# Ten groups of signs instead of four made during the projection of x, and the bias constant of layer norm 1 added to each block's result

## The chip, the cores and the metric

The kernel runs on 1 core of one Trainium2 chip. The metric is the device time of one execution in microseconds (us), lower is better. A core has five engines that run side by side, each through its own queue in order: TensorE (PE, matmuls; PEld is its weight load), VectorE (DVE), ScalarE (ACT), GpSimd (POOL) and SyncE (SP, here only a queue that issues DMAs). They wait for each other through semaphores. DMAs are issued by SP and by ACT.

## The reference

One graph attention layer with a feed-forward part, N = 8192 nodes of 512 features, F = 64, a dense random 0/1 adjacency matrix `adj` of 8192 x 8192 int32 (256 MB, read once):

```python
h = _layernorm(x, ln1_g, ln1_b)
Wh = h @ W                                   # 8192 x 64
f_src = Wh @ a[:F_OUT, 0]
f_dst = Wh @ a[F_OUT:, 0]
e = f_src[:, None] + f_dst[None, :]
e = jnp.where(e >= 0, e, ALPHA * e)
att = jax.nn.softmax(jnp.where(adj > 0, e, MASK_VAL), axis=1)
h_prime = att @ Wh
attn_out = h_prime @ fc_w.T + fc_b
x = x + attn_out
h2 = _layernorm(x, ln2_g, ln2_b)
m = jax.nn.gelu(h2 @ fc1_w.T + fc1_b, approximate=False)
m = m @ fc2_w.T + fc2_b
return x + m
```

`exp(leaky(f_src_i + f_dst_j))` is a product of a factor of i and a factor of j on either side of the sign of `f_src_i + f_dst_j`. So the kernel never makes the 8192 x 8192 scores. It makes two byte masks, "edge and sum positive" and "edge and sum negative", and multiplies each with a table of 8192 rows (`uv`: Wh times the factor of j, split into three bf16 parts).

## The kernel before, in words

**Projection of x (0 to about 97 us).** 16 pieces of 512 rows of x come by DMA into four buffers. For each piece PE transposes (L713), ACT moves the transpose to `xT` (L529), PE projects it (L731), DVE makes the statistics (L950, L956), POOL the inverse deviation (L470, L472), and DVE keeps the result (`keep_wh`, L989 to L994): a product with the inverse deviation, then the constant row `crow` that comes from ln1's bias is added to the 64 columns of Wh (`whs`) and to the two columns of f_src and f_dst (`sd_tab`).

**Blocks.** 16 blocks n of 512 target nodes follow. For each, 16 pieces of adj of 1 MB (512 KB by SP, 512 KB by ACT; the first 20 pieces by other splits) are loaded, turned into bytes by ACT (`to_bytes`, L592), transposed by DVE (`turn_piece`, L1046). A piece is 1/16 of the block. A *group* b is 1/16 of the block's sources. Its signs are made of four chunks k: DVE makes the first (`own_signs`, L1056, one compare each), ACT the rest (`take_signs`, L602), from a row of f_src that was broadcast to `srows`. DVE then makes the two masks of the group (L1070, L1072) and PE multiplies both with `uv` (`attend`, 32 matmuls, L788 and L790). `act_chunks` says how the four chunks are shared, two and two as a rule.

**Slots.** Each engine goes through 16 slots j per block in an order written out in `slot`. In slot j ACT makes the signs of group j + 3 and the bytes of piece j + 6, DVE makes the masks of group j + 2 and turns piece j + 5, PE attends to group j. The second half of the layer for block n - 1 and n - 2 (fc, layer norm 2, fc1, gelu, fc2) lies between them. Block 1 is the first in which fc and fc1 run, and it also loads and splits fc1's and fc2's weights (`load_w`, 16 DMAs of 256 KB).

**The first pieces.** Pieces 0 to 19 (4 of them of block 1) have places of their own in memory that later holds weights and h; pieces from 20 on go through `adj_ring`, two places, and piece q is asked for when piece q - 2 has become bytes. All DMAs for pieces 0 to 19 are issued by SP in the order of its queue. Four small DMAs (`s_rows_of`, L373) store the column f_src to memory in packets of 16 bytes, so that it can be read back as rows (`snat`, L377, and `srows`, L328). PE waits for `snat` before group 8 of block 0.

**Early signs.** In pieces 11 to 14 of the projection the signs of groups 0 to 3 of block 0 are made already (`EARLY_SIGNS`; L549 on ACT). For them the first quarter of f_src is stored (L362) at piece 8 of SP's loop and read back at its piece 10.

Of the kernel before, what the change touches and what calls it, by code (L numbers as in the profile page):

```python
# [24 lines left out]
F32 = mybir.dt.float32  # L25
# [12 lines left out]
P = 128  # L38
# [26 lines left out]
def gat_layer(nc, x, adj, columns, fc_wT, fc_b, fc1_wT, fc2_wT, fc2_b, out):  # L65
# [19 lines left out]
    EARLY_SIGNS = {11: 0, 12: 1, 13: 2, 14: 3}  # L85
# [12 lines left out]
    def act_chunks(n, b):  # L98


        return range(1 if n and b in (3, 4, 5) else 2, 4)

    EV = 14
# [4 lines left out]
    with ExitStack() as ctx:  # L108
# [12 lines left out]
        with ExitStack() as staged:  # L121
            staged.enter_context(nc.sbuf_tensor("below_staged", [P, 12288], F32))
            adj_last = staged.enter_context(nc.sbuf_tensor("adj_last", [P, 4, 2048], I32))
        with ExitStack() as raw:
# [7 lines left out]
        w1h = sb("w1h", [P, KC, HID], F32R)  # L132
        uv = sb("uv", [P, NT, 2 * PART], BF16)
# [20 lines left out]
        wh_scaled = sb("wh_scaled", [P, 2, 4, F + 2], F32)  # L154
# [59 lines left out]
        crow = srows[:, 1, 128:194]  # L214
# [12 lines left out]
        sbm = signs[:, :, :].bitcast(FP8).rearrange("p c (i k) -> p c i k", k=4)  # L227
        sbi = signs[:, :, :].bitcast(I8).rearrange("p c (i k) -> p c i k", k=4)
        sbu = signs[:, :, :].bitcast(U8).rearrange("p c (i k) -> p c i k", k=4)
# [14 lines left out]
        wh_step = sem("wh_step")  # L244
# [56 lines left out]
        def _(sp):  # L301
# [29 lines left out]
            def s_rows_of(q, b0, b1):  # L331

                return s_dram[0:1, QC * q + P * b0:QC * q + P * b1].rearrange("a (b p k) -> (a p) b k", p=Q, k=4), \
                    s_tab[Q * q:Q * q + Q, 4 * b0:4 * b1].rearrange("p (b k) -> p b k", k=4)

# [18 lines left out]
            for b in range(4, NBL):  # L354
# [1014 lines left out]
```

## Time and profile before

| | us |
|---|---|
| median of 3 runs | 1680.4 (1678.6 to 1683.07) |
| the profiled execution's own time | 1674.66 |
| span of its profile | 1672.9 |
| PE busy | 1621.9 (97%) |
| DVE busy | 1257.4 (75%) |
| ACT busy | 1187.7 (71%) |

Times below are counted from the span's start. Busy is time in which an engine worked on an instruction; matmuls are pipelined, so PE counts as busy while one is under way. "Idle before" names what ended the wait. The DMA share is the mean busy share of the 16 DMA engines; their packets overlap a little, so full is read as about 1.06.

### The profile page before, as it was taken

The numbers are of one execution on the slowest core, as the hardware profiler recorded it, in microseconds if no ns is written. First come the engines' busy times: TensorE is split into PE (matmuls) and PEld (weight loads), VectorE is DVE, ScalarE is ACT, GpSimd is POOL, SyncE is SP. The second block draws the span as 40 slices with busy tenths as digits, with TensorE's granted clock in tenths as the row PEclk, the third lists the DMA queues.
The fourth block names the chain that finished last, engine by engine and source line by source line (L and its number), as shares of the span: only waits on it lengthen the run. The fifth ranks groups of instructions, "written<-read, shape, count | busy, mean of one in ns | idle before, by whom it ended". The sixth has DMA issues, their size and how long they took to land.

```text
span 1672.9 us, 34510 instructions
## 1 busy us (share of the span) xinstructions
PE 1621.9 (97%) x14153; PEld 1494.8 (89%) x14153; DVE 1257.4 (75%) x2383; ACT 1187.7 (71%) x1514; POOL 69.6 (4%) x169
## 2 busy tenths in 40 slices
PE   9977889999999999999999999999999999999988
PEld 9956879999999999999999999999999999999977
DVE  7789888786777777786777777786777778786642
ACT  3679888777777777777777777777777777777222
POOL 1200000000000000000000000000000000000000
PEclk9998999999999999999999999999999999999999
DMA  9999998889888888988888889888888889987010
GB/s 236 263 247 237 247 250 210 195 200 214 206 208 206 203 202 211 200 197 213 207 206 206 204 199 214 200 197 213 205 209 204 203 199 214 203 195 188 25 38 26
DMA packets 175501, 330.49 MB, mean 198 GB/s; under 512 B 21168, under 2 KB 21360, under 8 KB 173296
## 3 DMA queue, kind: packets, MB, share of 16 engines
q1 hardware_dynamic: 106992, 202.43, 49.1%
q10 hardware_dynamic: 68352, 125.86, 33.7%
q8 instruction: 111, 1.82, 0.5%
q14 instruction: 46, 0.38, 0.1%
HBM read 311.41 MB, written 16.81 MB: 196 GB/s over the span
## 4 chain that ended last, share of the span: by engine, by line
PE 89%; DMA 4%; ACT 4%; DVE 2%; issue 1%; SPq 0%; ACTq 0%; POOL 0%; POOLq 0%; DVEq 0%
PE acc L788 19%; PE acc L790 19%; PE turn L832 7%; PE turn L834 7%; PE turn L833 7%; PE rowp L845 7%; PE rowp L844 7%; PE rowp L843 7%; DMA adj_ring<-in_adj 3%; PE rowp L731 2%; ACT byte_ring L592 2%; PE turn L821 2%; PE turn L713 1%; PE turn L811 1%; DMA work<-in_x 1%
## 5 line engine op out<-in xcount | busy, mean ns | idle before, releaser
L788 PE MATMUL acc<-uv,edges 128*128 128x195 bf16 x4096 | 736.3, 250 | 21.9 <-DVE edges L1072 18.1
L790 PE MATMUL acc<-uv,signs 128*128 128x195 bf16 x4096 | 734.2, 250 | 0.0
L788 PEld LDWEIGHTS acc<-uv,edges 128*128 128x128 fp8e4 x4096 | 405.2, 99 | 86.5 <-issue 64.7
L592 ACT ACTIVATE byte_ring<-adj_ring 128x2048 int8<-128x2048 int32 x238 | 451.9, 1899 | 36.0 <-DVE edges L1046 21.3
L602 ACT ACTIVATE signs<-srows,sd_tab 128x512 int8<-128x512 f32 x549 | 433.3, 869 | 20.6 <-PE acc L790 20.6
L790 PEld LDWEIGHTS acc<-uv,signs 128*128 128x128 fp8e4 x4096 | 404.1, 99 | 0.7
L633 ACT ACTIVATE m_f<-turn,c 128x256 f32<-128x256 f32 x256 | 121.1, 473 | 359.0 <-PE turn L834 359.0
L832 PE MATMUL turn<-h,w1h 128*128 128x256 f32 x1024 | 302.3, 295 | 1.9 <-DVE h L1169 1.9
L834 PE MATMUL turn<-h,w1l 128*128 128x256 f32 x1024 | 288.7, 282 | 0.0
L833 PE MATMUL turn<-h,w1h 128*128 128x256 f32 x1024 | 288.6, 282 | 0.0
L1174 DVE TENSOR_TENSOR m_l<-m_f,m_h 128x256 fp32r<-128x256 f32 x256 | 107.6, 421 | 178.4 <-ACT m_h L634 178.4
L1056 DVE TENSOR_SCALAR signs<-srows,nd_tab 128x512 uint8<-128x512 f32 x467 | 216.3, 514 | 23.4 <-PE acc L790 23.3
L845 PE MATMUL rowp<-w2h,m_l 128*128 128x512 f32 x512 | 202.4, 395 | 0.0
L843 PE MATMUL rowp<-w2h,m_h 128*128 128x512 f32 x512 | 201.2, 393 | 1.2 <-DVE m_l L1174 1.1
L844 PE MATMUL rowp<-w2l,m_h 128*128 128x512 f32 x512 | 201.8, 394 | 0.0
L832 PEld LDWEIGHTS turn<-h,w1h 128*128 128x128 f32 x1024 | 194.4, 190 | 6.8 <-DVE h L1169 2.5
L833 PEld LDWEIGHTS turn<-h,w1h 128*128 128x128 f32 x1024 | 194.9, 190 | 4.1
L834 PEld LDWEIGHTS turn<-h,w1l 128*128 128x128 f32 x1024 | 194.4, 190 | 0.0
L1072 DVE SCALAR_TENSOR_TENSOR edges<-edges,signs 128x512 uint32<-128x512 uint32 x256 | 177.1, 692 | 8.8
L1046 DVE STREAM_TRANSPOSE edges<-byte_ring 128x512 uint32<-128x512 uint32 x256 | 172.1, 691 | 11.7 <-ACT byte_ring L592 8.5
L1070 DVE SCALAR_TENSOR_TENSOR signs<-edges,signs 128x512 uint32<-128x512 uint32 x256 | 171.2, 669 | 2.2
L1169 DVE TENSOR_TENSOR h<-turn,h 128x512 fp32r<-128x512 f32 x60 | 41.5, 692 | 108.2 <-ACT h L627 108.2
(125 smaller groups left out, 1496.9 us busy)
## 6 DMA issues: line engine op xcount, KB each, us to landing
adj_ring<-in_adj SPq DMA_DIRECT2D x480, 256.0 KB, 4.1
adj_ring<-in_adj ACTq DMA_DIRECT2D x472, 256.0 KB, 5.3
xnext<-in_x SPq DMA_DIRECT2D x32, 512.0 KB, 7.4
out_rows<-xrows SPq DMA_DIRECT2D x32, 512.0 KB, 5.7
adj_ring<-in_x SPq DMA_DIRECT2D x28, 256.0 KB, 10.1
uv<-in_adj SPq DMA_DIRECT2D x24, 256.0 KB, 11.4
adj_more<-in_adj SPq DMA_DIRECT2D x24, 256.0 KB, 13.9
adj_last<-in_adj SPq DMA_DIRECT2D x24, 256.0 KB, 13.2
```

Of the source, the lines that this page charges most:

```text
L592: act.activation(byte_ring[:, i % BYTES, :].bitcast(I8), adj_at(16 * n + i), ACT.Sign, scale=-1.0, bias=0.5)\
L602: last = act.activation(sbi[:, b % CR, :, k], srows[:, n % 2, :], ACT.Sign, bias=d_tab[:, 4 * b + k:4 * b + k + 1])
L788: pe.matmul(acc[:, s, 0:PART], eb[:, (b // 4) % 2, b % 4, P * s:P * s + P, k], uv[:, c, 0:PART], start=(c == 0), stop=(c == NT - 1), skip_ ...
L790: mm = pe.matmul(acc[:, s, PART:2 * PART], sbm[:, b % CR, P * s:P * s + P, k], uv[:, c, PART:2 * PART], start=False, stop=(c == NT - 1), s ...
L832: pe.matmul(to[:, 0:256], w, h2h[:, p, c, :], start=(c == 0), stop=False)
L833: pe.matmul(to[:, 0:256], w, h2l[:, p, c, :], start=False, stop=False)
L834: mm = pe.matmul(to[:, 0:256], wl, h2h[:, p, c, :], start=False, stop=(c == KC - 1))
L843: pe.matmul(rowp[:, t, :], hi, w2h[:, h, :], start=(h == 0), stop=False)
L844: pe.matmul(rowp[:, t, :], hi, w2l[:, h, :], start=False, stop=False)
L845: mm = pe.matmul(rowp[:, t, :], lo, w2h[:, h, :], start=False, stop=(h == HC - 1))
L1056: last = dve.tensor_scalar(sbu[:, b % CR, :, k], srows[:, n % 2, :], nd_tab[:, 4 * b + k:4 * b + k + 1], float(EDGE_BYTE), ALU.is_lt, ALU. ...
L1072: dve.scalar_tensor_tensor(e, e, EDGE_WORD, sg, ALU.bitwise_and, ALU.bitwise_xor).then_inc(mask_step, 1)
```

## The change

- The signs of groups 0 to 9 of block 0 are made in pieces 8 to 14 of the projection, groups 4 to 9 into a new buffer `sign_more`. It lies where xnext, m_h, m_l, hcat and hT are later, so `load_x(0, 0)` now waits until six groups have been attended to.
- Of groups 2, 3, 5, 6, 8, 9 DVE makes three chunks and ACT one; of groups 10 to 15 of block 0 and groups 0 to 2 of block 1 DVE makes one and ACT three.
- `keep_wh` only multiplies, straight from PSUM: two instructions instead of three. The constant is added to f_src and f_dst for 16 tiles at once after every fourth piece (`keep_sd`). For Wh it is added to the finished attention result of each block, one DVE instruction more in `attention_rows`.
- The first quarter of f_src is stored and read back by ACT's queue, in pieces 5 and 6. The four later stores stand behind pieces 12 to 15 in SP's queue, and wait for `sd_ready`.

```diff
-    EARLY_SIGNS = {11: 0, 12: 1, 13: 2, 14: 3}
+    EARLY_SIGNS = {8: (0,), 9: (1,), 10: (2, 3), 11: (4,), 12: (5, 6), 13: (7,), 14: (8, 9)}
+    SIGNED = 10
...
-        return range(1 if n and b in (3, 4, 5) else 2, 4)
+        if n == 0 and b < SIGNED:
+            return range(3 if b in (2, 3, 5, 6, 8, 9) else 2, 4)
+        return range(1 if n == 0 or n == 1 and b < 3 or b in (3, 4, 5) else 2, 4)
...
+        def signs_free(q):
+
+            return q - 7 if q < SIGNED + CR else q + 1 - CR
...
-                if b == 8:
-
-                    sp.wait_ge(wh_ready, 4)
-                    sp.dma_start(*s_rows_of(0, 0, 4)).then_inc(first_s_stored, 16)
-                if b == 10:
-                    sp.wait_ge(first_s_stored, 16)
-                    load_srows(0)
...
             sp.wait_ge(wh_ready, NBL)
+            for i in range(12, EARLY + RING):
+                load_early(i)
+            sp.wait_ge(sd_ready, 4)
             for q in range(4):
                 sp.dma_start(*s_rows_of(q, 0 if q else 4, 16)).then_inc(s_stored, 16)
-            for i in range(12, EARLY + RING):
-                load_early(i)
             sp.wait_ge(s_stored, 64)
...
+            sp.wait_ge(masks_used, 6)
             load_x(0, 0)
...
+                    if b == 5 and k == 0:
+
+                        act.wait_ge(sd_ready, 1)
+                        act.dma_start(*s_rows_of(0, 0, 4)).then_inc(first_s_stored, 16)
+                    if b == 6 and k == 3:
+                        act.wait_ge(first_s_stored, 16)
+                        act.dma_start(srows[:, 0, :], s_dram[0:1, 0:512].to_broadcast([P, 512])).then_inc(srow_landed, 16)
...
-                if not (last and j >= 13 or n == 0 and j < 1):
+                if not (last and j >= 13 or 16 * n + j + 3 < SIGNED):
                     take_signs(n + (j + 3) // 16, (j + 3) % 16)
...
-                dve.tensor_tensor(wh_scaled[:, u % 2], got, rstd[:, u % 2, :].unsqueeze(2).to_broadcast([P, 4, F + 2]), ALU.mult)\
-                   .then_inc(wh_step, 1)
-                dve.wait_ge(wh_step, b + 1)
-                dve.tensor_tensor(whs[:, bass.ds(4 * b, 4), :], wh_scaled[:, u % 2, :, 0:F],
-                                  crow[:, 0:F].unsqueeze(1).to_broadcast([P, 4, F]), ALU.add)
...
+                dve.tensor_tensor(whs[:, bass.ds(4 * b, 4), :], got[:, :, 0:F], each.to_broadcast([P, 4, F]), ALU.mult)
...
+            def keep_sd(st):
+
+                dve.wait_ge(wh_ready, 4 * st + 4)
+                tiles = sd_tab[:, :, 16 * st:16 * st + 16]
+                dve.tensor_tensor(tiles, tiles, crow[:, F:F + 2].unsqueeze(2).to_broadcast([P, 2, 16]), ALU.add)\
+                   .then_inc(sd_ready, 1)
...
+                    ev.did(dve.tensor_tensor(hp, hp, crow[:, 0:F].unsqueeze(1).to_broadcast([P, SUB, F]), ALU.add))
+                    ev.wait()
                     ev.did(dve.tensor_copy(hcat[:, :, 0:F], hp))
```

What stands in the queues now. DVE at the end of the projection, before (pieces 14 and 15; `own_signs` is L1056, `keep_wh` L989 to L994):

```order
L989 TENSOR_TENSOR wh_scaled<-rowp,rstd 128x264
L992 TENSOR_TENSOR whs<-wh_scaled,srows 128x256
L994 TENSOR_TENSOR sd_tab<-wh_scaled,srows 128x4x2
L1046 STREAM_TRANSPOSE edges<-byte_ring 128x4x4x32
L1056 TENSOR_SCALAR signs<-srows,nd_tab 128x512 x2
L989 TENSOR_TENSOR wh_scaled<-rowp,rstd 128x264
L992 TENSOR_TENSOR whs<-wh_scaled,srows 128x256
L994 TENSOR_TENSOR sd_tab<-wh_scaled,srows 128x4x2
L1253 TENSOR_REDUCE dmax<-sd_tab 128x1
```

and in the changed kernel (`own_signs` is L1083 there, `keep_wh` L1009 and L1010, the sum with the constant L1279):

```order
L1009 TENSOR_TENSOR whs<-rowp,rstd 128x256
L1010 TENSOR_TENSOR sd_tab<-rowp,rstd 128x4x2
L1073 STREAM_TRANSPOSE edges<-byte_ring 128x4x4x32
L1083 TENSOR_SCALAR sign_more<-srows,nd_tab 128x512 x6
L1009 TENSOR_TENSOR whs<-rowp,rstd 128x256
L1010 TENSOR_TENSOR sd_tab<-rowp,rstd 128x4x2
L1279 TENSOR_TENSOR sd_tab<-sd_tab,crow 128x2x16
L1284 TENSOR_REDUCE dmax<-sd_tab 128x1
```

Between the transpose and the last piece's `keep_wh` stand six compares instead of two, and one addition stands ahead of the maximum.

SP after the projection, before (L319 pieces of adj, L373 the four stores, L377 `snat`, L328 `srows`, L340 weights):

```order
L319 DMA adj_last<-in_adj 32x4x512 x8
L373 DMA f_src_rows<-sd_tab 32x12x4
L373 DMA f_src_rows<-sd_tab 32x16x4 x3
L319 DMA adj_last<-in_adj 32x4x512 x8
L319 DMA adj_ring<-in_adj 32x4x512 x8
L377 DMA m_f<-f_src_rows 64x128
L319 DMA adj_more<-in_adj 32x4x512 x8
L328 DMA srows<-f_src_rows 128x512
```

and in the changed kernel (L338 pieces of adj, L383 the stores, L385 `snat`, L347 `srows`):

```order
L338 DMA adj_last<-in_adj 32x4x512 x16
L338 DMA adj_ring<-in_adj 32x4x512 x8
L383 DMA f_src_rows<-sd_tab 32x12x4
L383 DMA f_src_rows<-sd_tab 32x16x4 x3
L385 DMA m_f<-f_src_rows 64x128
L338 DMA adj_more<-in_adj 32x4x512 x8
L347 DMA srows<-f_src_rows 128x512
```

The 16 DMAs of pieces 12 to 15 moved ahead of the stores, so that nothing stands between the stores and `snat`, which waits for their landing.

ACT in the first slots of block 0, before (L592 bytes, L602 signs, L579 parts of `uv`):

```order
L592 ACTIVATE byte_ring<-adj_more 128x2048
L602 ACTIVATE signs<-srows,sd_tab 128x512 x2
L592 ACTIVATE byte_ring<-adj_more 128x2048
L579 ACTIVATE uv<-work 128x16x65 x2
L602 ACTIVATE signs<-srows,sd_tab 128x512 x2
L592 ACTIVATE byte_ring<-adj_last 128x2048
```

and in the changed kernel (L612 bytes, L621 signs, L599 parts of `uv`):

```order
L612 ACTIVATE byte_ring<-adj_more 128x2048 x4
L599 ACTIVATE uv<-work 128x16x65 x2
L612 ACTIVATE byte_ring<-adj_last 128x2048 x2
L599 ACTIVATE uv<-work 128x16x65 x2
L612 ACTIVATE byte_ring<-adj_last 128x2048
L621 ACTIVATE signs<-srows,sd_tab 128x512 x3
```

Six times two chunks are gone from ACT's slots 1 to 6; from slot 7 on it makes three chunks a slot instead of two.

## Rows read from the trace of the kernel before

**Rows 1.** Busy time by stretch: stretch, us, engines, PE clock, DMA share, GB/s

```profile
12.00:92.00 80.00, 79.57 (x743) 79.23 (x740) 63.80 (x184) 45.95 (x77) 19.55 (x32) 1.00 1.03 256
98.00:177.00 79.00, 56.70 (x532) 50.12 (x530) 75.69 (x121) 67.31 (x64) 0.00 (x0) 0.91 1.03 243
177.00:228.00 51.00, 38.27 (x370) 36.13 (x370) 39.01 (x75) 42.45 (x45) 1.53 (x4) 0.90 1.02 246
...
300.00:1580.00 1280.00, 1280.00 (x11281) 1179.85 (x11279) 972.14 (x1798) 940.40 (x1188) 42.96 (x112) 1.00 0.85 200
```

**Rows 2.** The chain that ended last, 162 to 228 us: shares, then start, us, what

```profile
by line: DMA adj_ring<-in_adj 86.7%; ACT byte_ring L592 17.5%; issue 4.8%; ACT signs L602 3.9%; ACT w1h L615 2.4%; ACTq L517 1.7%; DVE h L1169 1.3%; ACT h L627 0.9%; PE turn L832 0.7%; ACT w2h L618 0.5%; PE turn L834 0.2%; PE turn L833 0.2%
...
162.84 14.93 DMA adj_ring<-in_adj
...
213.87 9.20 DMA adj_ring<-in_adj
...
227.39 0.39 PE turn L832
```

**Rows 3.** PE's waits, 177 to 228 us: us in total, times, longest

```profile
PE turn L811 <- ACT hT L622: 6.6, 1, 6.6
```

**Rows 4.** Busy time by stretch, at the four stores and after (columns of rows 1)

```profile
120.00:124.00 4.00, 0.00 (x0) 0.00 (x0) 1.80 (x4) 4.00 (x4) 0.00 (x0) 0.82 0.50 71
...
144.00:176.00 32.00, 23.89 (x251) 22.66 (x252) 31.55 (x57) 29.95 (x31) 0.00 (x0) 0.95 1.07 251
```

**Rows 5.** DVE in order of time: start, us, what, [idle before]

```profile
94.07 0.71 DVE L1046 STREAM_TRANSPOSE edges<-byte_ring 128x512 uint32<-128x512 uint32 x1 [3.11 <-ACT byte_ring L538]
94.70 0.87 DVE L1056 TENSOR_SCALAR signs<-srows,nd_tab 128x512 uint8<-128x512 f32 x2
95.46 0.42 DVE L989 TENSOR_TENSOR wh_scaled<-rowp,rstd 128x264 f32<-128x264 f32 x1
...
124.17 0.71 DVE L1046 STREAM_TRANSPOSE edges<-byte_ring 128x512 uint32<-128x512 uint32 x1 [1.71 <-ACT byte_ring L592]
...
177.05 1.97 DVE L1079 TENSOR_REDUCE work<-acc 128x130 f32<-128x390 f32 x4
```

**Rows 6.** ACT in order of time (columns of rows 5)

```profile
120.83 1.57 ACT L602 ACTIVATE signs<-srows,sd_tab 128x512 int8<-128x512 f32 x2
122.25 1.88 ACT L592 ACTIVATE byte_ring<-adj_more 128x2048 int8<-128x2048 int32 x1
...
177.79 1.91 ACT L592 ACTIVATE byte_ring<-adj_ring 128x2048 int8<-128x2048 int32 x1 [3.53 <-DMA adj_ring<-in_adj]
```

**Rows 7.** SP's queue in order of time: start, us of issuing, what

```profile
101.58 7.52 SPq L319 DMA_DIRECT2D adj_last<-in_adj  x8
109.14 9.89 SPq L373 DMA_DIRECT2D f_src_rows<-sd_tab  x4
...
129.59 8.19 SPq L319 DMA_DIRECT2D adj_more<-in_adj  x8
```

**Rows 8.** DMAs issued at 37.9, 116.7, 119.1, 152.3, 152.6, 179.7; last: us to landing

```profile
f_src_rows<-sd_tab SPq DMA_DIRECT2D x1, 2.0 KB, 13.8
...
f_src_rows<-sd_tab SPq DMA_DIRECT2D x1, 8.0 KB, 6.8
...
adj_last<-in_adj SPq DMA_DIRECT2D x1, 256.0 KB, 7.0
...
w_raw<-in_fc_wT SPq DMA_DIRECT2D x1, 256.0 KB, 19.0
...
adj_ring<-in_adj ACTq DMA_DIRECT2D x1, 256.0 KB, 9.0
...
adj_ring<-in_adj SPq DMA_DIRECT2D x1, 256.0 KB, 3.5
```

**Rows 9.** DVE in slot 3 of a later block, and after the last block

```profile
756.83 0.43 DVE L1174 TENSOR_TENSOR m_l<-m_f,m_h 128x256 fp32r<-128x256 f32 x1 [1.17 <-ACT m_h L634]
...
1588.74 0.42 DVE L1092 TENSOR_TENSOR work<-work,den 128x256 f32<-128x256 f32 x1
```

More of the change, by code:

```diff
@@ L132, in gat_layer @@
         w1h = sb("w1h", [P, KC, HID], F32R)
+        xnext = sb("xnext", [P, 2, D], F32)
+        m_h = sb("m_h", [P, 2, 256], F32R)
+        m_l = sb("m_l", [P, 2, 256], F32R)
+        hcat = sb("hcat", [P, SUB, P], F32R)
+        hT = sb("hT", [P, SUB * P], F32R)
         uv = sb("uv", [P, NT, 2 * PART], BF16)
@@ L243, in gat_layer @@
         rstd_ready = sem("rstd_ready")
-        wh_step = sem("wh_step")
+        sd_raw = sem("sd_raw")
+        sd_ready = sem("sd_ready")
         x_turned = sem("x_turned")
@@ L546, in early_sign @@
                     act.wait_ge(srow_landed, 16)
-                if k == 2:
-                    act.wait_ge(wh_ready, b + 1)
-                done = act.activation(sbi[:, b, :, k], srows[:, 0, :], ACT.Sign, bias=d_tab[:, 4 * b + k:4 * b + k + 1])
+                if k == act_chunks(0, b).start:
+                    act.wait_ge(sd_ready, b // 4 + 1)
+                done = act.activation(sign_bytes(b, I8)[:, :, k], srows[:, 0, :], ACT.Sign,
+                                      bias=d_tab[:, 4 * b + k:4 * b + k + 1])
                 if k == 3:
@@ L568, in _ @@
             early_bytes(3, 0, 1)
-            act.wait_ge(table_step, 5)
+            act.wait_ge(table_step, 7)
             act.activation(u_tab[:, :, 0], d_tab, ACT.Exp, bias=dmax[:, 2:3])
@@ L598, in take_signs @@
                     act.wait_ge(srow_landed, 16 * n + 16)
-                if not (16 * n + b < CR):
-                    act.wait_ge(masks_used, 16 * n + (b + 1 - CR))
+                act.wait_ge(masks_used, signs_free(16 * n + b))
                 for k in act_chunks(n, b):
-                    last = act.activation(sbi[:, b % CR, :, k], srows[:, n % 2, :], ACT.Sign,
+                    last = act.activation(sign_bytes(16 * n + b, I8)[:, :, k], srows[:, n % 2, :], ACT.Sign,
                                           bias=d_tab[:, 4 * b + k:4 * b + k + 1])
@@ L975, in _ @@
             dve.wait_ge(prep_sums, 1)
-            prep.did(dve.tensor_copy(crow, rowp[:, 0, 0:66]))
+            prep.did(dve.tensor_copy(crow[:], rowp[:, 0, 0:66]))
             for c in range(KC):
@@ L1049, in own_signs @@
             def own_signs(n, b):
-                if not (16 * n + b < CR):
-                    dve.wait_ge(masks_used, 16 * n + (b + 1 - CR))
+                if not (16 * n + b < SIGNED):
+                    dve.wait_ge(masks_used, signs_free(16 * n + b))
                 if b == 0:
@@ L1055, in own_signs @@
                 for k in range(act_chunks(n, b).start):
-                    last = dve.tensor_scalar(sbu[:, b % CR, :, k], srows[:, n % 2, :], nd_tab[:, 4 * b + k:4 * b + k + 1],
+                    last = dve.tensor_scalar(sign_bytes(16 * n + b, U8)[:, :, k], srows[:, n % 2, :], nd_tab[:, 4 * b + k:4 * b + k + 1],
                                              float(EDGE_BYTE), ALU.is_lt, ALU.mult)
@@ L1064, in masks @@
                 e = edges[:, st % 2, 512 * (b % 4):512 * (b % 4) + 512]
-                sg = signs[:, b % CR, :]
+                sg = sign_words(16 * n + b)
                 if b % 4 == 0:
@@ L1197, in slot @@
                     add_out(n - 2, 1)
-                if not (last and j >= 13 or n == 0 and j < 1):
+                if not (last and j >= 13 or 16 * n + j + 3 < SIGNED):
                     own_signs(n + (j + 3) // 16, (j + 3) % 16)
@@ L1241, in _ @@
                     turn_piece(0, EARLY_TURN[b])
-                if b in EARLY_SIGNS:
-                    own_signs(0, EARLY_SIGNS[b])
+                for early in EARLY_SIGNS.get(b, ()):
+                    own_signs(0, early)
                 if b == 1:
                     split_fc()
-                if b == 3:
-                    dve.wait_ge(wh_ready, 4)
-                    tab.did(dve.tensor_scalar(nd_tab[:, 0:16], d_tab[:, 0:16], -1.0, None, ALU.mult))
-                    tab.wait()
+                if b % 4 == 3 and b < 15:
+                    keep_sd(b // 4)
             dve.wait_ge(wh_ready, NBL)
+            tiles = sd_tab[:, :, 48:NT]
+            dve.tensor_tensor(tiles, tiles, crow[:, F:F + 2].unsqueeze(2).to_broadcast([P, 2, 16]), ALU.add)\
+               .then_inc(sd_ready, 1)
+            dve.wait_ge(sd_ready, 4)
             tab.did(dve.tensor_reduce(dmax[:, 0:1], d_tab, AX_X, ALU.max))
-            tab.did(dve.tensor_scalar(nd_tab[:, 16:NT], d_tab[:, 16:NT], -1.0, None, ALU.mult))
+            tab.did(dve.tensor_scalar(nd_tab[:, 48:NT], d_tab[:, 48:NT], -1.0, None, ALU.mult))
             dve.wait_ge(dmax_ready, 1)
```

44 lines of the change are left out of this document (24 added, 20 removed).

## The prediction, as it was put on record

> **What bounds the kernel now.** I read the busy time by stretch first [rows 1]. From 300 to 1580 us PE is busy for all of 1280 us and DMA is at 0.85: this part is PE's, and an edit elsewhere costs or saves nothing there unless it makes PE wait. The projection (12 to 92) is PE's too (79.57 of 80), and there the DMA engines are full (1.03). From 98 to 177, block 0, PE has only 56.70 of 79, while DVE has 75.69 and ACT 67.31. The change takes work from these two. But in both this stretch and the next, 177 to 228, the DMA share is 1.03 and 1.02, that is, full.
>
> So the second view is the chain of waits from 162 to 228 [rows 2]: 86.7% of it is the landing of pieces of adj in `adj_ring`, and it reaches PE only at 227.39. It says that the start of the long PE stretch is not set by DVE's and ACT's work in block 0 but by when piece 20 and the pieces behind it land. ACT was ready for piece 20 at 174.3 and stood 3.53 us for it until 177.79 [rows 6]. From there each piece is asked for when the one two before it is bytes, so a shift of piece 20 is a shift of all, and of PE at 227.39. PE itself stood 6.6 us at L811 in block 1 [rows 3]; that is spare time of PE, into which an earlier end of block 0 would fall.
>
> **The change part by part.** The sum is made against the profiled execution's 1674.66 us; the median of the runs is 1680.4, 5.7 above it, and I carry the difference over.
>
> *Projection, DVE and ACT.* `keep_wh` loses one of its three instructions, some 0.46 us a piece (start to start of L989 and the next in the order, nearly its duration of 0.42 [rows 5]). Two compares cost 0.76 to 0.95 us (94.70 to 95.46 [rows 5]). DVE has 63.80 of 80 in this stretch [rows 1], 16.2 us free; it gives back 16 x 0.46 = 7.4, and gets 24 - 8 = 16 compares more by piece 14, 16 x 0.43 = 6.9 us. These are even. Six compares at one piece run some 1.2 us over PE's 5.1 us a piece, but PE asks for a piece's result only a piece later, so I take 0 for PE. ACT gets 16 chunks where it had 8, 8 x 0.87 = 7 us, and had 34 us free [rows 1]: 0.
>
> *The end of the projection.* Here DVE waits 3.11 us for ACT's bytes, turns the piece, and only then makes the signs [rows 5]. Six compares stand there instead of two: 4 x 0.38 = 1.5 us. The shorter `keep_wh` gives 0.46 back, the added sum with its wait takes about 0.4. The tables of block 0 are 1.5 us late.
>
> *The first store and load on ACT's queue.* ACT issues the store at about 38.3 and wants it landed at 46.5. On SP's queue the same store took 13.8 us [rows 8], which would be 5.6 us too late. But there it stood behind SP's own loads: at 152.5 a load on SP's queue took 19.0 us to land and one of equal size on ACT's nearly empty queue 9.0 [rows 8]. With 9.0 as the upper bound the store lands at 47.3; I take no stall, with 0.8 as the other end. The Trainium skill says in "DMA: Bandwidth & Descriptors", section "Issuing engines are not separate DMA queues", that DMAs of all issuing engines interleave on the same 16 engines and that spreading them saves only the issuer's time. If that meant an equal landing, ACT would stand 5.6 us; rows 8 show 9.0 against 19.0, so that the place in the queue counts and the trace disagrees with that reading.
>
> *Block 0, DVE and ACT.* DVE loses the two compares of groups 4 to 9 (6 x 0.80 = 4.8 us) and one of two for groups 10 to 15 (2.4) and group 16 (0.4). Its waits for ACT at the start (1.71 and a smaller one of 0.65, 2.4 together [rows 5]) go, as ACT has nothing but bytes there. Less the late start of 1.5 this is 8.5 us. ACT loses 12 chunks (8.5 us at 0.71, half of 120.83 to 122.25 [rows 6]) and gets 6 back for groups 10 to 15 and 3 for 16 to 18 (6.4). With three chunks and a piece of bytes, 3 x 0.71 + 1.79 = 3.9 us a slot, ACT sets the pace from slot 7 on; I come to group 15's masks 6 us earlier. `snat` lands at about 144 as before (next part), so PE stands before group 8 until then; from 144 it needs 8 x 2.8 = 22.4 us and 1 to 2 more at half clock, and ends block 0 at 168 to 170 instead of 177.05 [rows 5]. So block 0 ends 7 to 8 us earlier, and ACT is ready for piece 20 at about 172 instead of 174.3.
>
> *What becomes of them.* Nothing, if piece 20 lands no sooner. Before piece 20 the queue carries a fixed load: pieces 12 to 19, eight weights, 20. The only slack in it is at the stores, where the share falls to 0.50 between 120 and 124, 0.57 x 4 = 2.3 us lost [rows 4]; from 144 to 176 it is 1.07. So the price of the change is decided by SP's order.
>
> *The four stores moved behind pieces 12 to 15.* The stretch after the stores now stands before pieces 16 to 19 instead of before 12 to 15, and it gets longer. Before: the stores' issue ends at 119.03 [rows 7], the next load is issued at once behind them and lands at 119.07 + 7.0 = 126.1 [rows 8], 7.0 us after. Now SP waits until the stores have landed (116.72 + 6.8 = 123.5, 4.5 us after their issue ended [rows 8]), issues `snat` (0.5), and then a load into an empty queue, which takes 3.5 us [rows 8]: 4.5 + 0.5 + 3.5 = 8.5, that is 1.4 us more. If the load takes 7.0 as before, it is 4.9 more. Against it, pieces 12 to 15 may pass at the pace that the queue had before the stores, 7.52 us for 8 loads, instead of 8.19 after them [rows 7]: 16 loads, 1.3 us. I take half of that: piece 20 lands 1.4 - 0.65 = 0.75 us later, bounds 0.1 and 4.9. The first floor can be lower still: -1.2, if the stores also drain in less time on that pace.
>
> *Group 18's third chunk on ACT.* It stands between the bytes of pieces 20 and 21, 0.7 us; part of it falls into waits for DMA. I take 0.4, bounds 0 and 0.7.
>
> *One DVE instruction more in every block.* 0.45 us (0.42 and the gap, as L1092 [rows 9]). In the middle blocks DVE next stands 1.17 us for ACT [rows 9] and PE never for DVE: 0, and 15 x 0.45 = 6.8 us if that cover were gone. After the last block the same chain stands in front of the `m_l` that PE waits for, so once 0.45 in full.
>
> The sum: 0.75 + 0.4 + 0.45 = +1.6 us, 1676.3 for the profiled execution, and 1682 for the median. A measurement of this kernel tells a change from none at about 0.3%, 5 us. So I forecast no change that can be told, with 1679 to 1687 as this case's own range.
>
> **The rivals.**
>
> *A. Block 0's gain is kept (faster).* The DMA engines are called full by a busy share of 1.07, at 251 GB/s [rows 4]. That is a share of time, not of what they can do. If pieces came faster when the queue is less deep, or if ACT and not the landing sets the pace in block 1, then block 0's 7.5 us would remain less the 1.6 above: 1674.5. For it: ACT's wait for piece 20 is only 3.5 us, and PE's at L811 6.6 [rows 3, 6]. Against it: 86.7% of the chain [rows 2] and the full share from 98 to 228 [rows 1]. The Trainium skill gives in "DMA: Bandwidth & Descriptors", section "Specifications", 358 GB/s as the HBM limit of one core, so that by it 251 would not be a limit; an estimate by that figure is that the bytes of 144 to 176 would need 22 us instead of 32, and this rival would hold. The most that the trace shows for pieces of adj is 8 loads of 256 KB in 7.52 us, 279 GB/s [rows 7], with the share still full, so it bears the forecast more than the figure.
>
> *B. The stores' wait empties the queue (slower).* One mechanism: SP stands at the stores' landing with nothing behind them in the queue. If the first load after needs 7.0 us and not 3.5 and the early pieces gain nothing, piece 20 is 4.9 us late; with 0.7 and 0.45 this is +6.1, 1686.5. It decides from the point where piece 20 lands after 181.5. Against it: the empty queue's 3.5 us at 179.7 [rows 8].
>
> *C. The first store is as slow on ACT's queue as on SP's (no change).* ACT stands 5.6 us at 46.5 and PE with it. Block 0 then starts 5.6 us later; its 7 to 8 us of gain cover this, and ACT is ready for piece 20 at about 177.7, just in time. The time would be 1682 to 1684.
>
> *D. The change does not do what it says:* PE's end of block 0 does not move, because ACT with three chunks a slot sets the pace. Then the time is the forecast's too, as nothing there is on the chain; I count it with the forecast.
>
> **How the numbers follow.** Forecast (with C and D) 0.66, A 0.21, B 0.10, other slower mishaps 0.03. Of the forecast's 0.66 some 0.02 reach above 5 us. So faster by over 0.3% 0.21, within 0.3% 0.64, slower 0.15. The time is that of the likeliest, 1682. The range must take in part of A (down to 1674.5) and of B: 1674.5 to 1686.5.
>
> **What would show it.** In the new profile: the signs of ten groups end by about 97.5; the maximum is made about 1.5 us later; DVE's sum of the parts (the end of block 0) starts at 169 to 170; the DMA share has its dip near 136 to 143 instead of 120 to 124; ACT stands longer for piece 20, about 6 us, and gets it at 177.5 to 180; PE stands longer at the first fc of block 1, about 13 us instead of 6.6; the first L832 of PE comes at 227 to 230. The forecast is wrong if the dip is gone or hidden, if piece 20 lands before 175, or if PE's long stretch starts before 223 or after 232.

## The result: 1690.5 us, 0.67% slower

The changed kernel takes 1690.53 us (median of 4 runs, 1689.69 to 1693.6), the kernel before 1679.5 in the same comparison (1677.23 to 1683.07). The ratio is 1.0067, with a 95% interval of 1.0045 to 1.0089. The forecast was 1682.0 with a range up to 1686.5, so it was wrong, and on the side that it had called the least likely (slower, 0.15). The profiled execution took 1689.69 us (span 1687.9), that of before 1674.66.

Busy time by stretch, the changed kernel (columns of [rows 1], which has the same four stretches of before):

```profile
12.00:92.00 80.00, 75.91 (x660) 75.33 (x659) 56.58 (x168) 43.09 (x72) 18.20 (x29) 0.94 0.97 226
98.00:177.00 79.00, 55.85 (x477) 48.14 (x477) 65.90 (x106) 64.04 (x62) 1.28 (x2) 0.83 1.00 222
177.00:228.00 51.00, 39.27 (x389) 37.36 (x387) 35.71 (x68) 39.45 (x41) 0.78 (x2) 0.90 1.00 248
300.00:1580.00 1280.00, 1280.00 (x11282) 1181.32 (x11281) 982.27 (x1818) 947.73 (x1195) 40.93 (x110) 1.00 0.86 202
```

The long stretch from 300 us on is PE's as before. What differs is the first row: PE has 3.7 us less work in it, its mean clock is 0.94 where it was 1.00, and the DMA share is 0.97 where it was 1.03. The forecast had priced this stretch at nothing.

The chain that ended last, from piece 20 of adj to PE's first L851, which is L832 in [rows 2] (start, us, what):

```profile
177.92 16.03 DMA adj_ring<-in_adj
193.98 1.91 ACT byte_ring L612
...
229.61 8.78 DMA adj_ring<-in_adj
...
242.72 0.39 PE turn L851
```

Piece 20 lands at 193.98, before at 177.79 [rows 6]. PE's first L851 is at 242.72, before at 227.39 [rows 2]. The span is 15.0 us longer, PE's start 15.3, piece 20's landing 16.2. So the difference is made before piece 20 and carried to the end with about 1 us less. That is the mechanism on which the forecast rested; it had looked for the cost in the wrong place. PE's long stretch starts at 242.72, after the 232 that the prediction had named as a sign of being wrong.

### Where the chain begins to be late

ACT in order of time in pieces 5 to 8 of the projection (start, us, what, idle before). The rows of L538 come 1.28 us apart with 0.68 idle; then ACT is held up twice:

```profile
38.12 0.34 ACTq L579 DMA_DIRECT2D f_src_rows<-sd_tab  x1
...
46.28 0.60 ACT L538 ACTIVATE xT<-turn 128x512 f32<-128x512 f32 x1 [0.68 <-PE turn L732]
48.23 0.35 ACTq L582 DMA_DIRECT2D srows<-f_src_rows  x1
49.06 0.60 ACT L538 ACTIVATE xT<-turn 128x512 f32<-128x512 f32 x1 [2.19 <-PE turn L732]
...
55.48 0.60 ACT L538 ACTIVATE xT<-turn 128x512 f32<-128x512 f32 x1 [0.68 <-PE turn L732]
59.12 0.86 ACT L558 ACTIVATE signs<-srows,sd_tab 128x512 int8<-128x512 f32 x1 [3.04 <-DMA srows<-f_src_rows]
```

The store is issued at 38.12 and has landed when ACT issues the load of `srows` at 48.23, 10.1 us later. ACT's next `xT` is 1.5 us late (2.19 idle instead of 0.68), but what it waits for is PE's turn, and PE waits for the x of piece 7 (PE in order of time):

```profile
48.37 0.66 PE L732 MATMUL turn<-ident,work 128*128 128x128 f32 x4 [1.29 <-DMA work<-in_x]
```

So the store was slow, and yet its landing held nobody up: x landed 0.1 us after it. The kernel before has no such wait at this place. Why this x came late is not shown; PE's wait for it is 0 to 1.3 us in the changed kernel and its variants. The load of `srows` ends ACT's wait at 59.12, 10.9 us after its issue. ACT wants it at 56.1, for the first sign of group 0, and stands 3.04 us. Here PE stands with it:

```profile
PE rowp L750 <- ACT xT L538: 2.5, 1, 2.5
...
PE turn L912 <- DMA m_f<-f_src_rows: 12.5, 1, 12.5
```

(PE's waits: us in total, times, longest; the second row is `snat` in block 0.) And then this happens (busy time by stretch):

```profile
58.00:62.00 4.00, 1.54 (x8) 1.53 (x8) 3.22 (x10) 2.54 (x4) 0.95 (x2) 0.81 1.00 234
62.00:66.00 4.00, 4.00 (x22) 4.00 (x22) 0.96 (x3) 0.81 (x2) 0.26 (x1) 0.50 0.99 234
66.00:70.00 4.00, 4.00 (x21) 4.00 (x21) 3.80 (x11) 1.74 (x3) 1.42 (x2) 0.50 0.60 148
70.00:74.00 4.00, 4.00 (x37) 4.00 (x36) 1.02 (x4) 2.60 (x5) 0.00 (x0) 0.91 0.60 156
74.00:78.00 4.00, 4.00 (x40) 4.00 (x40) 3.19 (x10) 3.11 (x5) 1.26 (x2) 1.00 0.68 184
```

PE's busy time is 4.00 of 4 again from 62 on, but it does 22 matmuls in it instead of 40: the granted clock is 0.50, that is 1.2 GHz, from 60.5 to 70.7. In these 10.2 us it does 5.1 us of work. With 1.3 us of standing for x at 47 and 2.5 at 58 it is 8.9 us late. After the first of these two waits the clock stayed at 2.4 GHz until 60.5. SP asks for the next x only when PE has turned an earlier one, so its queue shows the same delay (SP in order of time, and below it the row of the kernel before):

```profile
58.04 14.37 SPq L324 DMA_DIRECT2D adj_ring<-in_x  x8
75.91 1.70 SPq L324 DMA_DIRECT2D xrows<-in_x  x4
...
139.92 10.03 SPq L383 DMA_DIRECT2D f_src_rows<-sd_tab  x4
157.49 0.46 SPq L385 DMA_DIRECT2D m_f<-f_src_rows  x1
```

```profile
67.25 1.70 SPq L305 DMA_DIRECT2D xrows<-in_x  x4
```

The x of piece 14 (`xrows`) is asked for at 75.91, before at 67.25: 8.7 us. From 66 to 78 the queue runs dry and the DMA share falls to 0.60, 0.60 and 0.68. That is (0.43 + 0.43 + 0.35) x 4 = 4.8 us of transfers against 1.03, and all that comes later, up to piece 20, stands behind it.

### The profile page after: what moved, and what is told of

It is laid out like the page before. It is cut to its first block, busy times and chain, and to the rows that moved or that the text cites. A ratio compares the mean times of both kernels' runs of the same rounds, so it can differ in the third digit from the quotient of the medians.

```text
span 1687.9 us, 34516 instructions
## 1 busy us (share of the span) xinstructions
PE 1629.9 (97%) x14153; PEld 1503.4 (89%) x14153; DVE 1257.5 (75%) x2386; ACT 1190.0 (71%) x1517; POOL 70.6 (4%) x169
## 4 chain that ended last, share of the span: by engine, by line
PE 86%; DMA 5%; SPq 5%; ACT 1%; DVE 1%; issue 1%; ACTq 0%; POOL 0%; POOLq 0%; DVEq 0%
PE acc L807 19%; PE acc L809 19%; PE turn L851 7%; PE turn L853 7%; PE turn L852 7%; PE rowp L862 7%; PE rowp L863 7%; PE rowp L864 7%; SPq L338 4%; DMA adj_ring<-in_adj 3%; PE turn L840 2%; DMA f_src_rows<-sd_tab 1%; PE rowp L750 1%; PE turn L830 1%; PE turn L831 1%; DMA adj_ring<-in_x 1%
## 5 line engine op out<-in xcount | busy, mean ns | idle before, releaser
L809 PE MATMUL acc<-uv,signs 128*128 128x195 bf16 x4000 | 714.4, 249 | 0.0
L612 ACT ACTIVATE byte_ring<-adj_ring 128x2048 int8<-128x2048 int32 x238 | 451.1, 1895 | 34.6 <-DVE edges L1073 21.6
L621 ACT ACTIVATE signs<-srows,sd_tab 128x512 int8<-128x512 f32 x546 | 430.1, 866 | 22.8 <-PE acc L809 22.8
L809 PEld LDWEIGHTS acc<-uv,signs 128*128 128x128 fp8e4 x4000 | 393.8, 98 | 0.4
L851 PE MATMUL turn<-h,w1h 128*128 128x256 f32 x1024 | 302.7, 296 | 1.8 <-DVE h L1198 1.8
L1083 DVE TENSOR_SCALAR signs<-srows,nd_tab 128x512 uint8<-128x512 f32 x448 | 207.8, 513 | 28.4 <-PE acc L809 28.3
L851 PEld LDWEIGHTS turn<-h,w1h 128*128 128x128 f32 x1024 | 194.2, 190 | 6.8 <-DVE h L1198 2.6
L1099 DVE SCALAR_TENSOR_TENSOR edges<-edges,signs 128x512 uint32<-128x512 uint32 x250 | 172.9, 692 | 8.6
L1097 DVE SCALAR_TENSOR_TENSOR signs<-edges,signs 128x512 uint32<-128x512 uint32 x250 | 167.1, 669 | 2.1
```

What stands on the lines that cost most here:

```text
L612: act.activation(byte_ring[:, i % BYTES, :].bitcast(I8), adj_at(16 * n + i), ACT.Sign, scale=-1.0, bias=0.5)\
L621: last = act.activation(sign_bytes(16 * n + b, I8)[:, :, k], srows[:, n % 2, :], ACT.Sign, bias=d_tab[:, 4 * b + k:4 * b + k + 1])
L809: mm = pe.matmul(acc[:, s, PART:2 * PART], sign_bytes(16 * n + b, FP8)[:, P * s:P * s + P, k], uv[:, c, PART:2 * PART], start=False, stop= ...
L851: pe.matmul(to[:, 0:256], w, h2h[:, p, c, :], start=(c == 0), stop=False)
L1083: last = dve.tensor_scalar(sign_bytes(16 * n + b, U8)[:, :, k], srows[:, n % 2, :], nd_tab[:, 4 * b + k:4 * b + k + 1], float(EDGE_BYTE), ...
L1099: dve.scalar_tensor_tensor(e, e, EDGE_WORD, sg, ALU.bitwise_and, ALU.bitwise_xor).then_inc(mask_step, 1)
```

## The experiments

Each was compared with the kernel before on the same chip, and its ratio is to that; several chips were used, so medians of two comparisons can be set side by side only roughly. The theory: ACT's wait for `srows` in piece 8 makes PE stand, its clock falls, x is asked for late, the DMA queue runs dry, and piece 20 is late. The rivals: the stores behind pieces 12 to 15; the shorter `keep_wh` and the new places in memory; ACT's wait for the store; the work moved into the projection; the store on ACT's queue by itself.

### One suspect at a time

**Signs and wait one piece later**

```diff
-    EARLY_SIGNS = {8: (0,), 9: (1,), 10: (2, 3), 11: (4,), 12: (5, 6), 13: (7,), 14: (8, 9)}
+    EARLY_SIGNS = {9: (0,), 10: (1, 2), 11: (3,), 12: (4, 5), 13: (6, 7), 14: (8, 9)}
...
-            return range(3 if b in (2, 3, 5, 6, 8, 9) else 2, 4)
+            return range(3 if b in (1, 2, 4, 5, 6, 7, 8, 9) else 2, 4)
...
-                    if b == 6 and k == 3:
+                    if b == 7 and k == 0:
```

The second pair of lines goes with the first: with two groups in more of the pieces, DVE makes three chunks of eight groups instead of six, and ACT two chunks fewer in all.

> The changed kernel with only the times of the early signs moved: groups 0 to 9 in pieces 9 to 14 of the projection instead of 8 to 14, and ACT waits for the first store at the start of piece 7 instead of the end of piece 6. Theory Q (the DMA queue ran dry because of a wait in the projection): ACT no longer stands 3.0 us for srows at piece 8, PE does not fall to half clock at 60 us, the SP queue is fed on time, piece 20 lands about 9 us earlier than in the changed kernel (194.2 us), and the time falls by 7 to 9 us, to 1681 to 1684. Rival L (the new places in memory, or DMA packets that are slower for another reason): it stays at 1688 to 1692. Rival V (DVE and ACT are given too much in the projection): no better, 1689 to 1693, since two pieces more have six compares.

Measured: 1680.5 us, ratio 1.0 (0.9986 to 1.0014). The loss is gone, though all else of the change is in this kernel, the stores' new place too.

**Stores ahead of pieces 12 to 15 again**, all else as changed (L383 back above the loop over `load_early(12)` to 15).

> The changed kernel with the four stores of f_src ahead of pieces 12 to 15 again, as in the kernel before (they still wait for sd_ready). Theory Q: the stretch after the stores is shorter, since SP has loads to issue behind them; piece 20 lands 2.6 us earlier, 1687 to 1689. Rival S (the order of the stores is the main cost): the whole loss goes, 1680 to 1682. Rival L: no effect, 1690 to 1691.

Measured: 1688.88, ratio 1.005 (1.0031 to 1.007). The stores' place is not the cause of the 11 us.

**Both edits together**

> Both edits at once: later early signs and the stores ahead of pieces 12 to 15. Theory Q: the two parts add up, piece 20 lands as in the kernel before (178 to 180), and the time is 1679 to 1682, the same as before, since block 0's gain is worth nothing while the pieces set the pace. Rival A of the prediction (block 0's gain is kept once the queue is fed): 1673 to 1677. Rival L: 1688 or more.

Measured: 1681.47, ratio 1.0002 (0.9987 to 1.0016).

**Only the bias constant moved**: the kernel before with `keep_wh`, `keep_sd`, the sum in `attention_rows` and the buffers of the changed one, and its own four groups of signs and order of DMAs.

> The kernel before with only the bias part of the change (no addition in keep_wh, keep_sd, one DVE instruction more in each block's result), the buffers at the places of the changed kernel, four groups of early signs in pieces 11 to 14, stores and loads in the order of before. Theory Q: 0.45 us at the end and nothing else, 1680 to 1681. Rival L: most of the loss is here already, 1686 to 1690, with DMA packets of 2 KB at about 149 ns instead of 125 ns from 92 to 118 us. A loss of 6 to 7 us would also come if each block paid for the DVE instruction.

Measured: 1680.34, ratio 1.0003 (0.9989 to 1.0016). One DVE instruction more in each block and the new places cost nothing that can be told.

### Which wait, and by what

The first experiment had moved two waits at once. The fifth and the sixth have one each.

**Signs from piece 8, wait for the store one piece later** (only the last edit above).

> The changed kernel with one edit: ACT waits for its first store of f_src and reads it back one piece later (after the first xT of piece 7 instead of the last of piece 6); the signs still begin at piece 8. Theory (ACT's wait for srows at piece 8 is what empties the DMA queue): the load of srows is issued at 50 us instead of 48.2, so ACT waits at its first early sign as long as before or 2 us longer (3 to 5 us), PE stands 3 to 5 us and falls to half clock, and the time stays at that of the changed kernel, 1689 to 1693. Rival (ACT's wait for the store at 47 us is the cause): 1680 to 1683.

Measured: 1694.34, ratio 1.0072 (1.0053 to 1.009).

**Signs from piece 9, wait for the store in piece 6** (only the first edit, and the shares of the chunks with it).

> The changed kernel with the signs of group 0 and those behind it one piece later, but ACT's wait for the store where it was (piece 6). Theory (the wait for srows at piece 8 is the cause): ACT waits 1 to 2 us at 47 us for the store, none at its first sign; PE does not stand and keeps its clock, and the time is within 0.15% of the kernel before, 1679 to 1683. Rival (the wait for the store is the cause): 1689 or more. Together with the run that keeps the signs and moves the wait, each cause stands alone once.

Measured: 1680.03, ratio 0.9992 (0.9975 to 1.0009). The loss goes with the wait for `srows` and not with that for the store. In the sixth kernel the store had landed at 47.8 and PE did not stand at all, and in the changed kernel, as said, the wait for it held nobody up. The kernels without the loss so far have no signs in piece 8; the two experiments on the length of the wait leave them there. PE's wait for the x of piece 7 is not the cause either: it was 0.5 us in the fifth kernel and 0.7 in the third, which has no loss. In the fifth kernel the load of `srows` was issued at 48.19 and there at 59.23, both nearly as in the changed one (48.23 and 59.12). ACT stood longer for it because it wanted it sooner, at 55.2 instead of 56.1, having been held up less at 47 (ACT in order of time):

```profile
59.23 0.86 ACT L558 ACTIVATE signs<-srows,sd_tab 128x512 int8<-128x512 f32 x1 [4.03 <-DMA srows<-f_src_rows]
```

**Store and load on ACT's queue, nothing else**, in the kernel before:

```diff
-                if b == 8:
-                    sp.wait_ge(wh_ready, 4)
-                    sp.dma_start(*s_rows_of(0, 0, 4)).then_inc(first_s_stored, 16)
...
+                    if b == 5 and k == 0:
+                        act.wait_ge(wh_ready, 4)
+                        act.dma_start(*s_rows_of(0, 0, 4)).then_inc(first_s_stored, 16)
...
```

> The kernel before with its first store of f_src and the load of srows moved to ACT's queue in pieces 5 and 6, nothing else; the first signs are in piece 11. Theory: ACT waits 1 to 2 us at 47 us for the store and nowhere else, the queue stays full, and the time is within 0.15% of the kernel before (1679 to 1683). Rival (a store or load on ACT's queue by itself disturbs the loads of x or of adj): 1684 or more.

Measured: 1681.13, ratio 0.9992 (0.9976 to 1.0008). ACT's queue by itself is harmless; here nobody wants the row before piece 11.

**A piece of adj ahead of the x of piece 13**, to keep the queue fed while PE is late:

```diff
-    EARLY_AFTER = {6: 0, 14: 1}
+    EARLY_AFTER = {6: 0, 12: 1}
```

> The changed kernel with SP's issue of adj piece 1 before the x of piece 13 instead of behind the x of piece 14; ACT's waits stay as they are. Theory (the loss is the DMA queue running dry at 66 to 78 us while PE stands and then works at half clock): 1 MB more is in the queue just then, 4 to 4.5 us of DMA, so piece 20 of adj lands 3 to 5 us earlier than in the changed kernel though ACT and PE stand as long, and the time is 1685 to 1688. Rival (PE's own lost time in the projection, not the transfers, is what is paid): x comes later, so the projection ends later and the time is 1690 to 1695.

Measured: 1687.48, ratio 1.0034 (1.0022 to 1.0046): 3 us of the 11 come back by the medians, 5 by the ratios, with ACT's and PE's waits still there (3.4 and 2.9 us). But its 12 runs lie between 1683.46 and 1693.94, and the profiled one is the slowest of them. In it PE was at 1.2 GHz for 20.5 us, from 60.3 on, twice as long as in the change, though it did not stand again after its one wait; why so long is not shown. At this pace the x of piece 14 was asked for only at 80.92, and the queue was empty from 78 to 82 instead (busy time by stretch):

```profile
70.00:74.00 4.00, 4.00 (x21) 4.00 (x22) 0.25 (x1) 1.79 (x3) 0.29 (x1) 0.50 1.00 244
74.00:78.00 4.00, 4.00 (x21) 4.00 (x21) 2.76 (x6) 1.51 (x3) 0.00 (x0) 0.50 0.66 161
78.00:82.00 4.00, 4.00 (x27) 4.00 (x26) 1.44 (x7) 1.67 (x3) 1.26 (x2) 0.66 0.01 4
```

The median speaks for the theory, the trace shows the price of the cure; I count it as support, not as proof.

### How long a wait it takes

**Only the last chunk of group 0 on ACT in piece 8**, the other three on DVE. All ten groups still begin in piece 8.

```diff
-            return range(3 if b in (2, 3, 5, 6, 8, 9) else 2, 4)
+            return range(3 if b in (0, 2, 3, 5, 6, 8, 9) else 2, 4)
...
+                        if b == 8:
+                            if k == 3:
+                                early_sign(0, 3)
...
```

> The changed kernel, but ACT makes only the last chunk of group 0's signs in piece 8, behind the fourth xT, and DVE the other three; group 1 and all others, the store and the wait for it stay. ACT then needs srows at about 58.8 us instead of 56.1, and srows lands at 59.3. Theory (PE stands, loses its clock and starves the DMA queue only where ACT waits for srows ahead of xT that PE needs): ACT waits 0.5 to 1 us, PE at most that, its clock stays, and the time is within 0.15% of the kernel before, 1679 to 1683. Rival (ten groups of signs from piece 8 on, that is 3 to 4 us more work on ACT and DVE, are themselves the cause): 1687 to 1691.

Measured: 1681.96, ratio 1.0006 (0.999 to 1.0022).

**The first store and its load 2.7 us sooner**, signs as changed: f_src's constant is added right behind piece 3.

```diff
-                    if b == 5 and k == 0:
+                    if b == 4 and k == 2:
...
-                    if b == 6 and k == 3:
+                    if b == 6 and k == 2:
...
+                if b == 3:
+                    keep_sd(0)
...
```

> The changed kernel with its first store about 2.7 us sooner (in piece 4, with the constant added to f_src right behind piece 3) and the load of srows as much sooner (piece 6, third xT); the signs stay at piece 8. srows then lands at about 56.3 us, and ACT, no longer held up at 47 us, wants it at 54.7: it waits 1 to 2 us instead of 3.0. Theory: PE stands 1 to 2 us. If that leaves it its clock the time is 1680 to 1683; if the clock falls all the same, 1685 to 1690. Rival (the wait's length does not matter, the work moved to pieces 8 to 10 does): 1689 to 1691.

Measured: 1679.83, ratio 0.9993 (0.9972 to 1.0014). ACT in order of time, and then two of the stretches shown above:

```profile
56.70 0.87 ACT L558 ACTIVATE signs<-srows,sd_tab 128x512 int8<-128x512 f32 x1 [1.59 <-DMA srows<-f_src_rows]
```

```profile
66.00:70.00 4.00, 4.00 (x41) 4.00 (x39) 3.90 (x12) 3.26 (x6) 0.87 (x2) 1.00 1.01 240
70.00:74.00 4.00, 4.00 (x40) 4.00 (x39) 3.15 (x10) 2.63 (x5) 0.40 (x1) 1.00 1.00 236
```

The signs are where the change has them, and ACT waits 1.45 us less for `srows`. (In this trace the x of piece 7 was in time as well, so PE's 1.3 us at 47 are absent too.) PE stands 1.0 us instead of 2.5, the clock stays at 2.4 GHz, the queue stays full, and all of the 11 us are gone. Put side by side, in the profiled executions but for the medians (us; "PE stands" is its wait for ACT in piece 8):

| kernel | ACT waits for `srows` | PE stands | at 1.2 GHz from 44 to 90 | piece 1 landed | piece 20 landed | median |
|---|---|---|---|---|---|---|
| signs from piece 9, wait kept | 0 | 0 | 0 | 82.9 | 184.1 | 1680.03 |
| one chunk in piece 8 | 0.95 | 0.4 | 0 | 82.4 | 186.1 | 1681.96 |
| store sooner | 1.59 | 1.0 | 0 | 83.0 | 186.8 | 1679.83 |
| **the change** | 3.04 | 2.5 | 10.2 | 88.6 | 194.0 | 1690.53 |
| change, stores first | 3.3 | 2.7 | 3.4 | 85.6 | 192.9 | 1688.88 |
| wait for the store moved | 4.03 | 3.5 | 10.2 | 88.7 | 197.4 | 1694.34 |
| a piece of adj ahead | 3.4 | 2.9 | 20.5 | 75.1 (asked for sooner) | 198.4 | 1687.48 |

The cost is not in proportion to the wait: nothing can be told up to 1 us of standing, and from 2.5 on it is some 7 to 14 us by the medians. Where between 1.0 and 2.5 it turns was not tried.

### The stores

**Stores behind pieces 12 to 15, in the kernel before**

> The kernel before with one edit: its four later stores of f_src stand behind adj pieces 12 to 15 in SP's queue, as the change puts them. Between piece 15 and piece 16 the queue then empties while SP waits for the stores; in the changed kernel that gap was 10.2 us from landing to landing against 7.0 between pieces 11 and 12 before. Theory: 2.6 to 3.2 us are lost on the way to piece 20, and half to all of it is kept to the end: 1681.5 to 1684 (0.1% to 0.2% more). Rival (pieces 12 to 15, earlier by the stores' time, give it back): 1680 to 1681, not to be told from the kernel before.

Measured: 1679.51, ratio 0.9993 (0.9977 to 1.0009): nothing that can be told. The hole is there in the trace (busy time by stretch; before, the share was 0.50 in one stretch of 4 us [rows 4]):

```profile
140.00:144.00 4.00, 1.90 (x22) 1.66 (x20) 3.93 (x5) 4.00 (x5) 0.00 (x0) 1.00 0.71 122
144.00:148.00 4.00, 0.79 (x5) 0.64 (x6) 3.96 (x8) 4.00 (x5) 0.00 (x0) 0.69 0.23 60
```

Against a full share of 1.07 it is (0.36 + 0.84) x 4 = 4.8 us, 2.5 more than the 2.3 of before. That is inside the forecast's bounds of 0.1 and 4.9, over its 0.75, and too small to be seen in 12 runs that spread over 13 us.

**Stores spread over the projection**, with the edits of the third experiment: a quarter of the columns is stored at pieces 8 and 12 of SP's loop and behind adj piece 3, and only the last quarter between pieces 11 and 12.

```diff
+                if b in (8, 12):
+                    sp.wait_ge(sd_ready, b // 4 - 1)
+                    store_rows(b // 4 - 2)
...
+                for q in range(0 if st else 1, 4):
+                    sp.dma_start(*s_rows_of(q, 4 * st, 4 * st + 4)).then_inc(s_stored, 16)
...
```

> The changed kernel with its signs and ACT's wait one piece later and the stores ahead of pieces 12 to 15 (the edits of the third experiment), and the stores of f_src spread: a quarter of the columns is stored at SP's pieces 8, 12 and behind adj piece 3, 128 packets each, and only the last quarter between pieces 11 and 12. Theory (the chain of DMAs up to piece 20 sets the end, and the gap of 2.6 us between pieces 11 and 12 comes from the stores' small packets with nothing else under way): the gap shrinks by 1 to 2 us, piece 20 lands as much earlier and the time is 1678 to 1680 (0.05% to 0.15% less than before). Rival (small packets cost the same engine time wherever they stand, or lengthen the projection): 1680 to 1683.

Measured: 1677.72, ratio 0.9996 (0.9977 to 1.0015). The hole is closed; the lowest stretch from 116 to 172 is

```profile
124.00:128.00 4.00, 0.06 (x1) 0.07 (x2) 2.77 (x6) 4.00 (x3) 0.00 (x0) 1.00 1.00 225
```

but the interval allows both a gain of 0.23% and none. It is also the one trace in which ACT did not wait for piece 20: that landed at 175.6, 2.2 us sooner than before, and ACT came to it at 175.79. The span is only 0.3 us shorter, so with the queue this quick something else holds the start; ACT's own work is the likely one, but no run isolates it. No kernel here is shown to beat the one before.

## Why the prediction was wrong

**What held.** The start of PE's long stretch follows piece 20. In 14 profiled executions, of kernels from 1672.6 to 1692.1 us of span, the span less the landing of piece 20 is between 1493.7 and 1497.0 us (before 1495.1, the change 1493.9, stores spread 1497.0, store sooner 1495.3). *Projection, DVE and ACT* at 0 holds for the instructions: with signs from piece 9 PE has 79.66 of 80 us. *One DVE instruction more in every block* is covered, and its 0.45 at the end is too small to be seen. *What becomes of them* (block 0's gain is worth nothing) and rival A (it is kept) were not put to the test, as no trace shows that gain (below). *The four stores* were under-priced by about 2 us in the trace, with no effect that the time shows; rival B falls. The working counts 24 compares for DVE and 16 chunks for ACT in the projection; by `act_chunks` it is 26 and 14, which leaves the term at 0.

**The step that failed** is *The first store and load on ACT's queue*: "no stall", bounds 0 and 0.8. Its heading names the load, its working only the store. Three points:

1. The price of the store was a little too low: 10.1 us against the bound of 9.0 from [rows 8]. Its landing held nobody up, as PE waited for x until 48.37.
2. The load behind it was not priced at all, nor who waits for it. Its place follows from numbers that were there: issued at 47.3 and 9.0 to landing as in [rows 8], so it is there at 56.3. ACT wants it some 8 us after the 46.5 of the forecast (at 55.1 in the kernel with the store sooner, at 56.1 in the change). That is a stall of up to 1.2 us even at the bound; with 10.1 and 10.9 it was 3.0. Every us by which the store is late makes the load later too. A move of a DMA that is read back is two landings, one after the other.
3. A stall of ACT before `xT` was taken as a stall of PE of the same length and no more. It cost PE its clock as well: 2.5 us of standing, then 5.1 us of lost work in 10.2.

**Rival C** had the stall at 46.5 and 5.6 us long, and put its price at 0 to 2 us, because block 0's gain of 7 to 8 us "covers this". This was the deeper error, and it contradicts the forecast's own first finding. Block 0's work is not on the chain, so its gain can cover nothing; x and adj share one queue, so that PE's delay is the DMA chain's delay. The first view said so: the DMA share is 1.03 in the projection as well [rows 1], and a full queue has no slack to give. With its 5.6 us paid in full C would have stood at 1687.6, above the 1686.5 at which the range ended.

**Block 0 ends 7 to 8 us earlier: it does not.** DVE's first L1106 (L1079 before) comes at 190.25, before at 177.05 [rows 5]; with stores spread, where nothing was late, at 177.57. In the changed kernel PE stood 12.5 us for `snat`, for which it had waited 0.4 us before, so its late block says little by itself. In the one with the stores spread PE waited 0.3 us for `snat`, and its row for the second half of block 0 points to the cause:

```profile
138.00:177.00 39.00, 30.60 (x306) 28.77 (x305) 33.09 (x54) 38.48 (x41) 0.00 (x0) 0.91 1.00 238
```

DVE is busy for 33.1 of 39 us and ACT for 38.5: with three chunks a slot ACT sets the pace, as rival D had it, and DVE stands 8.0 us for its bytes from 98 to 177. Where the bytes came slower (last section) it is the same: block 0 ends at 182.1 and 182.5 in the kernels with only the bias or only the store moved, and at 181.1 to 184.7 in the changed ones without the loss. In all of these PE also stands 8 to 17 us where it needs `snat`, so ACT as the cause is read from one trace and not isolated by a run. The forecast took DVE's saving for the block's. The step went into no number of the total, but it was the cover that rival C was given.

**How the 11 us divide.** Against the kernel with the store sooner, the closest to the change without the loss, piece 1 lands 5.6 us later (88.6 and 83.0), which is about the 4.8 us of the dry queue. Piece 20 lands 7.2 us later and the span is 5.8 longer. The medians differ by 10.7; of this the two traces can show only the 5.8, as the one with the store sooner is of an execution 4 us above its median. The 16 us between the traces of before and after are more than the change did: 6 to 9 of them are there in the kernels of the table without the loss as well, and the profiled execution of before moved its bytes faster (last section). What stays open is the rest behind piece 1. With stores first, PE was at 1.2 GHz for only 3.4 us and piece 1 came at 85.6, 1.4 us later than in the same kernel with signs from piece 9 (84.2), but piece 20 6.4 us later, because from piece 1 to piece 10 it took 45.3 us instead of 43.1, and from there to piece 12, with the stores between, 2.9 more. In the change, the second and the fifth kernel this stretch from piece 1 to 10 took 44.3 to 45.3 us, in the traces without a long wait 38.7 to 44.1. Their DMA packets of 2 KB took longer too: 148 to 151 ns in the four traces with a long wait, 145 or less in the ten without (last section). I have no cause for it.

## What to carry to other kernels

Where an edit issues a DMA whose data are read back, write down both landings and the instruction that first waits for the second, before anything else. Where the DMA share is full and the chain runs through the loads, a delay of whoever releases the next load can reach the end, and work saved off that chain does not buy it back. Here it did so once the delay was long enough to leave the queue dry. If an early use has to stay, begin its transfer earlier or let the first use be the last chunk: a load issued 2.7 us sooner brought 11 back.

## What the runs showed of the hardware

- Standing and clock: PE kept 2.4 GHz in the projection after standing 0.4 and 1.0 us for ACT and up to 1.3 us for x, and fell to 1.2 GHz for 3.4 to 20.5 us after standing 2.5, 2.7, 2.9 and 3.5. How long it stayed there does not follow the length of the wait (10.2, 3.4, 20.5 and 10.2 us in that order).
- A small transfer on a queue of its own is not quick when the other is full: 2 KB by ACT took 10.1 us, and the load of 256 KB behind it 10.9. The Trainium skill says in "DMA: Bandwidth & Descriptors", section "Issuing engines are not separate DMA queues", that the DMAs of all issuing engines interleave on the same 16 engines. This agrees with it more than the forecast had allowed, though the place in the queue counts as well: the same store took 9.6 to 10.3 us on ACT's queue in eleven traces, and 12.5 to 13.8 on SP's in three.
- A full DMA share is not one rate. From 66 to 70 us, with nothing but x under way and a share of 1.00, the kernel before moved 285 GB/s, and the one with the store sooner 240 at 1.01 (in its rows above). The row of the kernel before:

```profile
66.00:70.00 4.00, 4.00 (x39) 4.00 (x39) 2.54 (x9) 1.95 (x4) 1.21 (x2) 1.00 1.00 285
```

Its packets of 2 KB took 125 ns (median, 92 to 118 us), those with the stores spread 120, and in the twelve other profiled executions 141 to 151. That one kernel's times spread over 10 us and more fits this.
